# GpSimd waits at every 16th scatter of edge counts until all scatters issued so far have landed

## The edit

The wait for the group two back, after each group of 4 scatters, and the two waits behind the loop go. In their place, after each fourth group (16 scatters), GpSimd waits for all four semaphores at the values that everything issued so far gives them, and counts up `landed` by four at once.

```diff
                     for t in range(k * GT, (k + 1) * GT):
                         nc.gpsimd.indirect_dma_start(out=adj, out_offset=bass.IndirectOffsetOnAxis(ap=cell_i[:, t:t + 1], axis=0),
                                                      in_=cell_value[:, t:t + 1].bitcast(U8), in_offset=None).then_inc(scat[k % 4], 16)
-                    if k >= 2:
-                        pool.wait_ge(scat[(k - 2) % 4], 16 * GT * ((k - 2) // 4 + 1))
-                        pool.sem_inc(landed, 1)
-                for k in (GROUPS - 2, GROUPS - 1):
-                    pool.wait_ge(scat[k % 4], 16 * GT * (k // 4 + 1))
-                    pool.sem_inc(landed, 1)
+                    if k % 4 == 3:
+                        for g in range(4):
+                            pool.wait_ge(scat[g], 16 * GT * (k // 4 + 1))
+                        pool.sem_inc(landed, 4)
```

## The program it belongs to

```python
summed = jax.ops.segment_sum(x[src], dst, num_segments=N)      # layer 0, twice (two SAGE convolutions)
deg = jax.ops.segment_sum(jnp.ones((src.shape[0],), x.dtype), dst, num_segments=N)
agg = summed / jnp.maximum(deg, 1.0)[:, None]
out = agg @ Wl.T + bl + x @ Wr.T
...
agg = jax.ops.segment_sum(x[src], dst, num_segments=x.shape[0])  # layer 2
```

## Baseline

| what | before |
|---|---|
| median of the runs | 5877.49 us |
| the profiled execution | 5874.82 us, span 5873.0 us |
| mean granted TensorE clock | 0.783 |
| GpSimd busy | 3303.5 us (56%) |
| scatters, line 619 | 832, 844.5 us busy, 292.7 us idle before them |
| TensorE at line 1045, waiting for loads of `adj`, 600 to 1240 us | 330.0 us in 8 waits, the longest 46.1 us |

### Its profile

How to read it: one execution, slowest core, us unless ns; L and a number is a source line. 1 busy time by engine, 2 the same in 40 slices (tenths; PEclk the granted TensorE clock), 3 DMA queues, 4 the chain that set the end, 5 groups by cost and what they waited for, 6 DMA issues and landing times. The chain is left out here.

```text
span 5873.0 us, 76855 instructions
## 1 busy us (share of the span) xinstructions
PE 3546.5 (60%) x22333; PEld 2519.3 (43%) x22334; DVE 2282.6 (39%) x5693; ACT 1056.5 (18%) x2618; POOL 3303.5 (56%) x3335
## 2 busy tenths in 40 slices
PE   4367445449967555655575556554899245555555
PEld 2134223224434555555445555554345234444444
DVE  8630000060033333333443333334200666666665
ACT  0010000010003000000030000000100265666664
POOL 5777777500002777777627777776000177777774
PEclk8778667669988787777788787877999567777776
DMA  8321101322216112111161111222322022222222
GB/s 231 106 89 45 44 27 39 43 89 100 97 44 193 52 52 52 52 52 52 44 194 52 52 52 52 52 52 65 111 88 88 11 52 51 53 53 50 51 52 54
DMA packets 375419, 409.52 MB, mean 70 GB/s; under 512 B 93927, under 2 KB 310070, under 8 KB 365366
## 3 DMA queue, kind: packets, MB, share of 16 engines
q1 hardware_dynamic: 268854, 295.86, 16.2%
q0 software_dynamic: 106496, 112.78, 8.8%
HBM read 300.42 MB, written 107.98 MB: 70 GB/s over the span
## 5 line engine op out<-in xcount | busy, mean ns | idle before, releaser
L598 POOL DMA_INDIRECT GS<-xw_table,stage x1664 | 1592.4, 957 | 1353.8 <-issue 1188.1
L987 PE MATMUL psum<-GS 128*128 128x128 f32 x6656 | 1191.2, 353 | 889.6 <-issue 393.5
L987 PEld LDWEIGHTS psum<-GS 128*128 128x128 f32 x6656 | 1104.1, 259 | 983.5 <-issue 446.2
L1045 PE MATMUL psum<-HA,HT 128*128 128x512 fp8e4 (+1 forms) x5733 | 1211.3, 373 | 492.9 <-DMA HA<-adj 428.9
L598 POOL DMA_INDIRECT HA<-p_table,stage x832 | 865.1, 1040 | 858.3 <-DMA p_table<-HT 593.4
L1045 PEld LDWEIGHTS psum<-HA,HT 128*128 128x128 bf16 x5733 | 549.8, 99 | 1128.5 <-issue 474.2
L619 POOL DMA_INDIRECT adj<-cell_value,cell_i x832 | 844.5, 1015 | 292.7 <-issue 248.6
L1442 DVE TENSOR_SCALAR GS<-iota,dl,wt 128x256 f32<-128x256 f32 x1672 | 596.1, 417 | 301.5 <-issue 301.5
L1456 DVE TENSOR_TENSOR HA<-HA,psum 128x256 f32 x416 | 174.4, 419 | 1014.7 <-PE psum L987 1014.3
L1665 DVE SCALAR_TENSOR_TENSOR GS<-psum,keep,O 128x512 f32<-128x512 f32 (+1 forms) x26 | 18.7, 720 | 1173.6 <-PE psum L1062 809.7
L678 ACT ACTIVATE stage<-cell_i 128x4 int32 (+1 forms) x416 | 85.0, 205 | 1949.7 <-PE psum L987 1949.7
(11 more groups left out here) (293 smaller groups left out, 3456.4 us busy)
## 6 DMA issues: line engine op xcount, KB each, us to landing
HA<-adj SPq DMA_DIRECT2D x39, 1600.0 KB, 6.5
HA<-adj SPq DMA_DIRECT2D x39, 1536.0 KB, 9.9
HT<-dst_rows SPq DMA_DIRECT2D x212, 256.0 KB
xw_table<-HT SPq DMA_DIRECT2D x100, 512.0 KB, 4.0
adj<-O SPq DMA_DIRECT2D x13, 3136.0 KB, 26.4
GS<-xw_table,stage POOLq DMA_INDIRECT x1664, 2.5
adj<-cell_value,cell_i POOLq DMA_INDIRECT x832, 2.1
HA<-p_table,stage POOLq DMA_INDIRECT x832
```

What stands on the lines that cost most here:

```text
L598: nc.gpsimd.indirect_dma_start(out=to, out_offset=None, in_=table, in_offset=bass.IndirectOffsetOnAxis(ap=idx, axis=0)).then_inc(done, 16)
L987: last = nc.tensor.matmul(bank[g % 2][:, h * P:(h + 1) * P], S3[g % 2][:, j, h * P:(h + 1) * P], G3[g][:, j, :], start=(j == 0), stop=(j = ...
L1045: nc.tensor.matmul(bank[s][:, 0:w], Hs4[:, b, t, :], adj_tile[s][:, b * GW:b * GW + w], start=(b == 0 and t == 0), stop=(b == SRCS - 1 and ...
```

## Measured

Change in run time: +2.5%.

The changed kernel takes 6030.68 us (median of 8 runs, 6023.7 to 6033.42) where the kernel before takes 5876.89 us in the same comparison: a ratio of 1.0253, with a 95% interval of 1.0234 to 1.0272. The ratio is that of the means of the fast runs, and one run of the kernel before, at 11695.3 us, is no part of it. The profiled execution took 6024.85 us, its span is 6023.0 us, 150 us longer than before.

A forecast was written before the change was run, and what follows sets the result against it. The prediction took GpSimd's scatters to set the pace until about 1140 us, everything after following in sequence. Losses of 43 + 35 + 5 = 83 us gave 5960 us, with a range of 5922 to 6002 us.

The forecast's parts named there:

- a later last scatter: End of the scatters: TensorE's remaining work follows the last load in sequence, so any delay moves the end one for one.
- the old waits: Group boundaries before the change: waiting two groups back costs nothing, scatters follow at 1.26 us anyway, so removal gains nothing.
- the quiet places: 38 boundaries after the first 320 us: next scatter about 2.4 us after the last instead of 1.26, 43 us lost in all.
- the crowded first 320 us: First 13 boundaries, 216 scatters, median landing 5.3 us: up to 4.3 us lost each, 56 us in all, about 35 taken.
- the late count at the end: Load of the next to last column group: needs 207 groups, now counted only with 208, one group of 5 us later.
- The landing median of 2.1 us: Scatter landings: 2.1 us each, with 0.3 us to start again, putting the next scatter about 2.4 us after the last.

## Afterwards

### Why the prediction was wrong

Main cause: GpSimd empties its queue of scatters at 52 places, and the scatters set the pace of the first 1140 us. The last scatter starts 131 us later, and the whole time follows it. With the same waits at the same places, but for scatters issued a batch (16 scatters) earlier, so that nothing is emptied, the kernel took 5895.27 us, 23.4 us over the kernel before instead of 153.8, and GpSimd waited 0.3 us for landings instead of 121.2. These 23 us come at the end, from counting the landed groups by four.

The direction and the mechanism were forecast: a later last scatter moves the end one for one (131 + 23 - 4.5 us make up the 150 us of span), and the old waits that went away were worth next to nothing (with the waits a batch behind, the last scatter starts 0.9 us earlier than before the change). What failed are the sizes of the loss: the sum was 43 us for the quiet places, 35 us for the crowded first 320 us and 5 us for the late count at the end, 83 us in all, and the median rose by 154 us. In the traces the three measured 72, 59.3 and 23.2 us, less 4.5 us behind them. Two of the losses, a held scatter and the late landing of the padding edges, stood in no term of the sum:

- Quiet places: the emptied queue was to start again within 0.3 us, which makes 1.1 us a place and 43 us over 38 of them. It cost 1.75 us. From the start of the last scatter to the release it is 2.3 us, and then another 0.7 us until the next scatter runs (in the run with the padding scatters moved, a scatter starts at 1208.85 us, the load that waited for the count leaves at 1211.14, and the next scatter starts at 1211.86). The 0.30 us in the trace before is the distance of scatters that already stand in line; it was read as the time to start from nothing. From the 209th scatter on, over 38 places, the delay grew by 72 us: 38 x 1.75 = 66.5 us, and three gaps inside batches, about 1.7 us more than usual each, are most of the rest.
- First 320 us: 56 us were cut to 35 us, since crowding was to ease in an emptied queue. The delay at the 209th scatter is 59.3 us (409.79 against 350.47 us). Nothing was given back: in the run without the first wait, where no scatter is held, the first 208 scatters took 248.9 us of GpSimd's time, and 245.3 us before the change. The largest single loss stands at the first wait: the restart behind it fell into VectorE's row of 43 operations, and one scatter was held for 33.15 us, in which the kernel before issued 14. Without the wait at this place no scatter was held, the 33rd scatter started 21.9 us earlier and the 209th 14.6 us earlier, so that 44.7 us of the 59.3 stayed, and the kernel took 6011.07 us.
- The end: one group of 5 us was allowed for the count by four. It cost 23 us, because the last two scatters, which hold the padding edges, land late: the load that now waits for them left 37.4 us behind the last scatter. With the two scatters moved into the middle, a wait of 29.3 us from scatter to scatter arose there and the load left 2.31 us behind the last scatter. The landing median of 2.1 us was taken for the last group, too. With each landed group counted by itself, 17.6 of these us went away in the trace. The trace before had a sign of the late landing: TensorE waited 15.74 us for the second half of its next to last load, which came at 1179.59 us, 41 us behind the last scatter. The last landing of the last group came at 1178.1 us, late as in the changed kernel, only that no count made this load wait for it. The wait stands in both traces whose load leaves ahead of these landings (20.93 us with each group counted by itself) and in none whose load leaves behind them; how it comes about was not tested.

The held scatter agrees in part with a rule of the Trainium skill ("SBUF — State Buffer", section "SBUF: two separate sides"): an instruction of VectorE with two SBUF inputs and one of GpSimd that reads SBUF share a pair of ports, and whichever starts first has it for its whole length. The trace shows a scatter held not for one of VectorE's instructions but for 33.15 us, some 28 of 1.17 us.

The step from the last column group to the end was 4.5 us shorter than before, and by 3.0 to 5.8 us in each of the experiments too; why was not looked into.

### What to carry to other kernels

A wait for everything issued so far costs the landing and the restart of a queue that has run dry, here 3.0 us instead of 1.26 between two scatters; the same waits one batch behind let the scatters run on at 1.26 us. So let a wait trail the issue by more than a landing takes, and count finished pieces as finely as the readers ask for them. Before pricing an emptied queue by the median landing, look at what the slowest item is and where it stands in the order, and whether the view has a landing for every item: here it had none for the last eight scatters before the change, of which the last two were late then, too.

### What the runs showed of the hardware

- An indirect DMA of GpSimd starts 0.30 us behind the end of the one ahead when it stands in line. When the queue has been emptied, it starts about 0.7 us behind a load that the same count released (1211.86 against 1211.14 us, and 3.0 - 2.3 us). How the 0.7 us divide between the count and the restart was not measured.
- Beside VectorE's row of 1.17 us operations with two inputs, scatters that follow each other take 2.03 us each, two operations to a scatter. One that restarted from an emptied queue inside the row was held until the row was over, in all three runs that had one: 33.15, 32.10 and 30.18 us, from 0.49, 0.36 and 1.12 us into an operation. Scatters in line at 1.09 to 1.12 us into an operation were not held (0.97 to 0.99 us), so the offset alone does not decide it; what does stays open.
- The two scatters of padding edges land late wherever they stand, 20.9 and 34.3 us after their issue in the middle and 19.3 and 37.3 us at the end, and delay the landings of the scatters behind them, up to 40.8 us against 2.1 us ahead of them. A figure of the Trainium skill ("DMA: Bandwidth & Descriptors", section "Specifications") says that transfers under 512 B are done by reading, changing and writing back. All scatters here write single bytes, and apart from the held ones and those queued behind these two, every landing that the views know took 9.2 us or less, so that rule alone does not explain them.
- With the queue emptied at every 16th scatter, the 322nd, 530th and 738th scatter, 208 apart and inside a batch, start 2.98 to 2.99 us behind the one ahead instead of 1.26 us, in the changed kernel and in three of the four others, and not where the waits trail by a batch. What it is stays open.
